# Graph attention and a two-expert feed-forward: group order, scattered rows, weight split and result loads rearranged

## The edit

- x2 itself is transposed for the logits and scattered straight from `x_all`, whose rows now carry an id, the root and the first choice; the copies in `pay` go. The mean is taken out by centred weights (`centre` times w1, w2 and gate_w on TensorE), and the root is applied to the logits, in silu's scale and in the product of the two halves.
- The rest of the split weights is a TensorE product with minus the rounded part, added in PSUM; ScalarE copies it out in place of VectorE's subtraction.
- The first groups are written out as a list of steps per engine in place of the iterations; later groups use a loop of another order. Ranks take the two choices as separate products.
- The destination of each result row is worked out per tile on VectorE (`dest`). 12 row buffers and 36 result buffers replace 28 of each.
- A chunk of results waits only for tiles that the chunk before it did not wait for, is laid out with both choices side by side, and is loaded in halves.
- 16 products on TensorE at the start (`keep_warm`).

```diff
-            def scatter(g, slot):
-                wait(pool, pos_done, g + 1)
-                wait(pool, pay1_done, g + 1)
+            def scatter(g):
+                pool.wait_ge(pos_done, g + 1)
+                pool.wait_ge(first_done, g + 1)
...
-                                ap=pos[:, slot, k, q:q + 1].bitcast(U32), axis=0),
-                            in_=pay[:, slot, k, q, :], in_offset=None,
+                                ap=pos[:, g, k, q:q + 1].bitcast(U32), axis=0),
+                            in_=x_all[:, g * Q + q, :], in_offset=None,
...
-                pe.wait_ge(pay0_done, g + 1)
+            def x2_transposed(g):
+                pe.wait_ge(x2_done, g + 1)
                 wait(pe, h2T_copied, g)
+                wait(pe, w12_lo_done, WEIGHTS_AT_X2T[g])
                 for q in range(Q):
-                    last = nc.tensor.transpose(h2T_ps[:, q * N:(q + 1) * N], pay[:, g % PAYS, 0, q, 0:D], ident[:, :])
+                    last = nc.tensor.transpose(h2T_ps[:, q * N:(q + 1) * N], x_all[:, g * Q + q, 0:D], ident[:, :])
...
+            def weights_centred(e):
+                pe.wait_ge(w12_in[e % S], 32 + e // S * 32)
...
+                nc.tensor.matmul(h2T_ps[:, :], centre[:, :], w12_raw[:, e % S, :],
+                                 start=True, stop=False, skip_group_check=True).then_inc(w12_centred, 1)
+            def weights_less_rounded(e):
+                pe.wait_ge(w12_hi_done, e + 1)
+                nc.tensor.matmul(h2T_ps[:, :], minus[:, :], w12_split[:, e * W:e * W + 2 * H],
+                                 start=False, stop=True, skip_group_check=True).then_inc(w12_rest, 1)
...
+            def body(it):                          # TensorE
+                do(p_transposed, it - 2)
+                do(z_of_rows, it - 1)
+                do(weights_less_rounded, it - 2)
+                do(projected, it - 1)
+                do(h_transposed, it)
+                do(x2_transposed, it - 3)
+                do(rest_of_group, it - 5)
+                do(attended, it - 2)
+                do(ranks, it - 4)
+                do(logits, it - 3)
+                do(weights_centred, it - 1)
+                do(z_of_columns, it)
+
+            h_transposed(0)
+            z_of_columns(0)
+            z_of_rows(0)
+            projected(0)
+            h_transposed(1)
+            weights_centred(0)
+            projected(1)
...
-                for k in range(K):
-                    sp.dma_start(res[:, c % RES, k, 0:blocks(c) * D].rearrange("p (b d) -> p b d", b=blocks(c)),
-                                 res_v[:, k, STARTS[c]:ENDS[c], :]).then_inc(res_in[c % RES][k], 16)
+                for half, (b, end) in enumerate(halves(c)):
+                    sp.dma_start(res[:, c % RES, b:end, :, :], res_v[:, STARTS[c] + b:STARTS[c] + end, :, :])\
+                        .then_inc(res_in[c % RES][half], 16)
...
-                wait(sp, y_out[j], trip * 16)
-                sp.dma_start(rows_at(n, 0, ROW), rows_dram[bass.ds(first, P), :]).then_inc(rows_in[j], 16)
+                wait(sp, hid_done, n - V + 1)
+                sp.dma_start(rows_at(n, 0, ROW), rows_dram[bass.ds(first, P), :]).then_inc(rows_in[n % V], 16)
```

More of the change, by code:

```diff
@@ L289, in gnn_moe_kernel @@
         hid_done = sem("hid_done")
+        dest_done = sem("dest_done")
         hidT_done = sem("hidT_done")
@@ L308, in blocks, with do, root @@
             return ENDS[c] - STARTS[c]
-        def iterations(body):
-            for it in range(-2, GROUPS + 2):
-                body(it, it % 2)
+        def do(stage, g):
+            if valid(g, GROUPS):
+                stage(g)
+        def root(stage, k):
+            if valid(k, len(ROOTS)):
+                stage(k)
         def tiles(body, first):
@@ L321, in rows_at @@
         def rows_at(n, first, last):
[L322 to L323 removed]
+            return rows[:, n % V, first:last]
         def y_at(n):
[L326 to L327 removed]
+            return y[:, n % U, :]
         def table_at(early, table, n):
@@ L512, in _, with h_transposed @@
             last.then_inc(wa_step, 1)
+            keep_warm(WARM[1])
             pe.wait_ge(wa_copied, 2)
-            def normalised_transposed(g):
-                pe.wait_ge(pay0_done, g + 1)
+            def h_transposed(g):
+                for q in range(Q):
+                    pe.wait_ge(h_done, g * Q + q + 1)
+                    if q == 0:
+                        wait(pe, hT_copied, g)
+                    last = nc.tensor.transpose(hT_ps[:, q * N:(q + 1) * N], h[:, q * D:(q + 1) * D], ident[:, :])
+                last.then_inc(hT_done, 1)
@@ new lines, in projected, with p_transposed @@
+            def projected(g):
+                pe.wait_ge(hT_copied, g + 1)
+                wait(pe, wh_copied, g)
+                for q in range(Q):
+                    last = nc.tensor.matmul(wh_ps[:, q * D:(q + 1) * D], hT[:, q * N:(q + 1) * N], gw[:, :],
+                                            start=True, stop=True)
+                last.then_inc(wh_done, 1)
+            def p_transposed(g):
+                for q in range(Q):
+                    pe.wait_ge(prob_done, g * Q + q + 1)
+                    if q == 0:
+                        wait(pe, pT_copied, g)
+                    last = nc.tensor.transpose(pT_ps[:, q * N:(q + 1) * N], prob[:, q * N:(q + 1) * N], ident[:, :])
+                last.then_inc(pT_done, 1)
@@ new lines, in attended @@
+            def attended(g):
+                pe.wait_ge(pT_copied, g + 1)
+                pe.wait_ge(wh_copied, g + 1)
+                wait(pe, v_done, g)
+                for q in range(Q):
+                    last = nc.tensor.matmul(o_ps[:, q * D:(q + 1) * D], probT[:, q * N:(q + 1) * N],
+                                            wh[:, g % 2, q * D:(q + 1) * D], start=True, stop=True)
+                last.then_inc(o_done, 1)
+            def x2_transposed(g):
+                pe.wait_ge(x2_done, g + 1)
@@ new lines, in _ @@
+            gate_weights_centred()
+            x2_transposed(0)
+            attended(1)
+            logits(0)
+            projected(2)
+            weights_centred(2)
+            h_transposed(3)
+            ranks(0)
+            p_transposed(2)
+            weights_less_rounded(2)
+            z_of_columns(3)
+            z_of_rows(3)
+            x2_transposed(1)
+            attended(2)
+            h_transposed(4)
+            rest_of_group(0)
+            projected(3)
+            logits(1)
@@ new lines, in _ @@
+            weights_centred(3)
+            z_of_columns(4)
+            z_of_rows(4)
+            ranks(1)
+            p_transposed(3)
+            weights_less_rounded(3)
+            projected(4)
+            h_transposed(5)
+            x2_transposed(2)
+            attended(3)
+            weights_centred(4)
+            logits(2)
+            z_of_columns(5)
+            p_transposed(4)
+            z_of_rows(5)
+            rest_of_group(1)
+            ranks(2)
+            weights_less_rounded(4)
@@ new lines, in _ @@
+            projected(5)
+            x2_transposed(3)
+            h_transposed(6)
+            attended(4)
+            weights_centred(5)
+            z_of_columns(6)
+            logits(3)
+            for it in range(7, GROUPS + 1):
+                body(it)
+            p_transposed(GROUPS - 1)
+            weights_less_rounded(E - 1)
+            x2_transposed(GROUPS - 2)
+            rest_of_group(GROUPS - 4)
+            attended(GROUPS - 1)
+            early_experts_spread()
+            load_expert(0)
@@ L678, in _ @@
+            tile(-2)
+            ranks(GROUPS - 3)
+            logits(GROUPS - 2)
+            pe.wait_ge(w12_lo_done, E)
+            tile(-1)
+            x2_transposed(GROUPS - 1)
+            rest_of_group(GROUPS - 3)
+            ranks(GROUPS - 2)
+            tile(0)
+            logits(GROUPS - 1)
             tile(1)
-            normalised_transposed(GROUPS - 1)
+            rest_of_group(GROUPS - 2)
             tile(2)
-            logits(GROUPS - 1)
-            rest_of_group(GROUPS - 2)
+            ranks(GROUPS - 1)
@@ new lines, in root_exp, with normalised @@
+            def root_exp(k):
+                act.wait_ge(ln_done, k + 1)
+                if k > 0:
+                    gx, g2 = ROOTS[k - 1]
+                    if gx is not None:
+                        act.wait_ge(x_rstd_done, gx + 1)
+                    if g2 is not None:
+                        act.wait_ge(x2_rstd_done, g2 + 1)
+                at = root_columns(k)
+                nc.scalar.activation(rs0[:, at], lnv[:, at], ACT.Exp, scale=-0.5).then_inc(rs_done, 1)
+            def normalised(g):
+                act.wait_ge(x_shift_done, g + 1)
+                wait(act, hT_done, g)
+                for q in range(Q):
+                    nc.scalar.activation(h[:, q * D:(q + 1) * D], x_all[:, g * Q + q, 0:D], ACT.Identity,
```

(406 more changed lines are left out.)

755 lines of the change are left out of this document (330 added, 425 removed).

## What the kernel has to compute

```
x  = x  + elu(softmax(mask(leaky_relu(s1 + s2), adj)) @ Wh)     # Wh = layernorm(x) @ W; s1, s2 = Wh @ a
h  = layernorm(x)
logits = h @ gate_w + gate_b                                    # 16 experts, best 2 of the softmax, renormalised
x  = x + sum over the two chosen e:  gate_e * ((silu(h @ w1[e]) * (h @ w2[e])) @ w3[e])
```

## Where the time went without the edit

| | |
|---|---|
| time, median of 3 runs (lowest to highest) | 408.0 us (405.64 to 409.4) |
| profiled execution, time / span | 408.27 us / 406.5 us |
| mean granted TensorE clock (1 is full) | 0.937 |
| busy PE / DVE / ACT / POOL | 350.3 / 308.1 / 279.0 / 272.5 us |
| chain of waits, largest shares | PE 47%, DVE 10%, issue 5%, DMA 5% |

### Its profile

One profiled execution on the slowest core, in us unless ns is written; L12 is line 12 of the kernel. 1 busy time (PEld: TensorE's weight loads), 2 busy tenths in 40 slices (PEclk: granted clock), 3 DMA queues, 4 the chain that ended last, 5 costly groups with the idle time before them and its releaser, 6 DMA issues.

```text
span 406.5 us, 10848 instructions
## 1 busy us (share of the span) xinstructions
PE 350.3 (86%) x2348; PEld 295.9 (73%) x2348; DVE 308.1 (76%) x1429; ACT 279.0 (69%) x887; POOL 272.5 (67%) x286
## 2 busy tenths in 40 slices
PE   1787788888898895889999999999999999999950
PEld 1575676676676674657887888888887888888840
DVE  4677989989999989568866666666664777777782
ACT  2389889999999986534555555555556777777740
POOL 2000477777777777777777777777777777777770
PEclk9998989889989987579999999999999999999995
DMA  7644344444831113445313333333377365756854
GB/s 213 183 143 131 117 146 138 148 137 146 256 99 55 54 49 104 110 108 138 105 55 94 107 100 105 105 104 106 100 244 260 95 198 154 228 155 171 265 145 132
DMA packets 69125, 55.92 MB, mean 138 GB/s; under 512 B 9246, under 2 KB 62630, under 8 KB 69064
## 3 DMA queue, kind: packets, MB, share of 16 engines
q1 hardware_dynamic: 60392, 38.17, 34.0%
q0 software_dynamic: 8672, 17.06, 12.4%
HBM read 32.81 MB, written 23.37 MB: 138 GB/s over the span
## 4 chain that ended last, share of the span: by engine, by line
PE 47%; DVE 10%; issue 5%; DMA 5%; ACT 3%; POOL 2%; SPq 2%; POOLq 0%; DVEq 0%; ACTq 0%
PE bank L602 20%; PE bank L575 13%; PE bank L593 6%; PE bank L583 3%; DMA rows<-dispatched_rows 3%; DMA expert_results<-y,rows 2%; PE bank L624 2%; DVE top_i L1037 1%; POOL expert_results L496 1%; DVE x_stats L1007 1%; ACT work L743 1%; PE bank L530 1%; POOL dispatched_rows L485 1%; ACT pay L800 1%; DVE x_stats L1002 1%
## 5 line engine op out<-in xcount | busy, mean ns | idle before, releaser
L485 POOL DMA_INDIRECT dispatched_rows<-pay,pos x128 | 128.9, 1007 | 80.3 <-DVE pos L847 41.6
L602 PE MATMUL bank<-w_split,xT_hi 128*128 x286 | 126.3, 442 | 1.7 <-DVE xT_lo L936 1.7
L926 DVE TENSOR_TENSOR hid<-silu,bank 128x256 f32<-128x256 f32 x143 | 60.2, 421 | 61.5 <-ACT silu L710 60.4
L710 ACT ACTIVATE silu<-bank 128x256 f32<-128x256 f32 x143 | 54.8, 383 | 69.9 <-PE bank L602 69.3
L496 POOL DMA_INDIRECT expert_results<-y,rows x83 | 82.2, 990 | 25.3 <-issue 18.9
L575 PE MATMUL bank<-w3s,hidT 128*128 x572 | 87.6, 276 | 0.8 <-DVE end_i L1100 0.6
L575 PEld LDWEIGHTS bank<-w3s,hidT 128*128 128x128 f32 x572 | 75.0, 191 | 14.3 <-issue 1.7
L496 POOL DMA_INDIRECT expert_results<-spare x60 | 59.3, 989 | 18.3 <-issue 14.6
L602 PEld LDWEIGHTS bank<-w_split,xT_hi 128*128 128x128 f32 x286 | 54.8, 192 | 8.7 <-issue 2.3
L602 PE MATMUL bank<-w_split,xT_lo 128*128 x143 | 56.6, 396 | 0.0
L593 PE MATMUL bank<-ident,hid 128*128 128x128 f32 x286 | 55.0, 274 | 1.3 <-DVE hid L926 0.7
(11 more groups left out here) (148 smaller groups left out, 642.3 us busy)
## 6 DMA issues: line engine op xcount, KB each, us to landing
work<-expert_results SPq DMA_DIRECT2D x14, 512.0 KB, 4.3
rows<-dispatched_rows SPq DMA_DIRECT2D x83, 66.0 KB, 1.9
x_all<-in_x SPq DMA_DIRECT2D x16, 256.0 KB, 3.5
work<-in_adj SPq DMA_DIRECT2D x16, 256.0 KB, 3.0
w_split<-in_L_ffn_w SPq DMA_DIRECT2D x32, 128.0 KB
spare<-dispatched_rows SPq DMA_DIRECT2D x60, 66.0 KB, 1.9
out<-x_all SPq DMA_DIRECT2D x7, 512.0 KB
w3s<-in_L_ffn_w SPq DMA_DIRECT2D x16, 128.0 KB
```

The costliest lines, as they stand in the source:

```text
L485: nc.gpsimd.indirect_dma_start(out=rows_dram, out_offset=bass.IndirectOffsetOnAxis(ap=pos[:, slot, k, q:q + 1].bitcast(U32), axis=0), in_= ...
L602: last = nc.tensor.matmul(mlp_ps[n % 2][:, :], rows_part[:, n % 2, :], w[:, w_part:w_part + 2 * H], start=(k == 0), stop=(k == 2))
L710: nc.scalar.activation(silu[:, n % 2, :], mlp_ps[n % 2][:, 0:H], ACT.Silu).then_inc(silu_done, 1)
L926: nc.vector.tensor_tensor(hid[:, n % 2, :], silu[:, n % 2, :], mlp_ps[n % 2][:, H:2 * H], ALU.mult)\
```

## Measured

Change in run time: -3.4%.

The kernel took 393.52 us, median of 4 runs (392.84 to 393.68), against 407.03 us before (405.64 to 409.4, 4 runs): a ratio of 0.9659 with a 95% interval of 0.9607 to 0.9711. The profiled execution's span fell from 406.5 to 391.7 us, by 14.8 us.

What follows compares the result with a forecast made beforehand. The prediction took GpSimd's unbroken queue of 271 indirect transfers as the bound: first scatter near 34 us, 34 + 352 + 10 gives a 396 us span, the time about 1.5 us above it; 397 us predicted, range 389 to 405.

Steps and rivals of the forecast that it cites:

- has to leave the groups earlier too: TensorE fills the tile stage, about 185 to 391 us, so the kernel gains only if TensorE also leaves the groups earlier.
- The queue sets the end, not TensorE: GpSimd's 271 indirect transfers, about 1.30 us each, never wait for data after the first; what counts is the first's start.
- First scatter near 34 us: GpSimd's first row scatter, before at 44.52 us: 7 us from group 0's x2 to positions, 2 us saved ahead of x2.
- 352 us for the queue: GpSimd's 271 indirect transfers, their number unchanged, were to take 352 us after the first scatter's start.
- The rest of the sum: End of the kernel: 10 us of span after GpSimd's queue, and the time about 1.5 us above the span.
- TensorE near its limit: In the groups, TensorE gains about 2.2 us per group on some 7.7 us busy; a group every 8.5 to 9 us.
- The 35 us that I charged for the new products: Added TensorE load in the groups, in the slower case: 16 x 2.2 = 35 us.
- the rows said: Profile rows for TensorE's new products per expert: two f32 passes of 0.63 us and an fp32r product near 0.5 us.
- The first groups: Groups were to keep up with GpSimd: one every 8.5 to 9 us, against about 10.5 us for a group's eight scatters.
- The slower side: TensorE paces groups at over 10 us each, tiles end later, about 413 us; slower by over 1% had chance 0.07.

## Looking back

### Why the prediction was right, and where it missed

The prediction of 397 us rested on GpSimd's queue; the kernel took 393.5 us. The main cause is shown: GpSimd issues 271 indirect transfers one behind the other, this queue runs to the end both before and after with no gap longer than 1.04 us, and the change starts it at 32.43 us in place of 44.52 us. That is 12.1 us of the 14.8 us by which the span fell; the other 2.7 us are a shorter queue. With the first scatter held back by 9.3 us and nothing else changed, the kernel took 403.0 us, 9.5 us more.

The gain had a condition, which the prediction named (TensorE "has to leave the groups earlier too"): the results must be there when GpSimd comes to send them. Before, GpSimd sent the last eight tiles' results only 2.4 to 4.1 us after they were copied out, so behind the old tiles a queue 12.1 us earlier would have run into missing results. After the change the last copy ends 19.4 us earlier, at 372.8 us. No run put the early queue behind the old tiles, so this half is read from the traces.

- *The queue sets the end, not TensorE.* Right. TensorE started its third layer 25.7 us earlier, more than the queue could use: it stood still until the last groups' rows were scattered (2.85 us at 202 us, and 9.30 us with the scatter held back), and at the end its last result was copied out 8.7 us before GpSimd's last issue. With 5.3 us more of TensorE work in the tiles the kernel took 394.0 us. The Trainium skill ("DMA: Bandwidth & Descriptors", section "SWDGE vs HWDGE vs iDMA") says of a DMA issued from GpSimd that "a Q7 core runs C++ to compute the descriptor bytes", that is, one of GpSimd's own cores does that work. The trace agrees in that a transfer of 128 rows mostly holds GpSimd for 0.96 us, with 0.30 us of issue ahead of it.
- *First scatter near 34 us: 7 us behind x2 and 2 us saved ahead of it.* Close: 7.0 us from group 0's x2 to its positions, and 3.7 us saved ahead of x2, 1.6 us better in all. The prediction did not split this between the shorter way and the new order. The runs did: with the same operations in the later groups' loop the first scatter came at 41.45 us, so 3.1 us are what the new operations and that loop give together, and 9.0 us are the order written out for the first groups. The 16 products at the start are in both; without them the scatter came 0.7 us later. In the loop, group 0's positions wait behind group 1's x2 and other younger steps (38.86 against 32.14 us), and the first choice comes last.
- *352 us for the queue.* The term was mis-sized by 2.9 us: it took 349.1 us from first to last issue, about 2.7 us less than in the kernel before. The row scatters took 126.9 us in place of 128.9, the result scatters 140.1 in place of 141.5, with 0.7 us more waiting. The 2.0 us of the row scatters are the long ones: 14 took 1.22 to 1.46 us before, 8 after, most others 0.96 us. In both traces every one of the long ones was issued 0.06 to 0.3 us after VectorE began an operation on 128x512 elements whose two tensors both lie in SBUF (0.69 us), and the change has two of these per group in place of three. No run moved such an operation, so the cause is read from the traces; that the result scatters were 1.4 us shorter stays open. The rest of the sum held: 10.2 us from the last transfer to the end of the span for 10, and 1.8 us outside the span for 1.5.
- *TensorE near its limit, a group every 8.5 to 9 us.* Wrong in size: the later groups came every 7.7 to 8.3 us (positions at 96.43, 104.71, 112.80, 120.93, 128.66 us), where before the positions came every 9.3 us on average. The 35 us that I charged for the new products came out as 5.8 us more busy time over the whole kernel. The new products cost what the rows said (two passes of 0.63 us and one of 0.55 us per expert), but two products of 0.29 us per group that added the gate's bias went, and others got shorter: the products of the attention with Wh took 284 ns each in place of 341 between 50 and 150 us. The granted clock was 1.00 in each 25 us from 25 to 125 us, where before it was 0.86 to 0.93. The clock alone does not explain the shorter products, as others (`wa_rep` with the transposed h) took 275 ns in both kernels; what does explain them stays open. The section on the clock gate in "TensorE: Matmul & The Clock Gate" of the Trainium skill says that the throttled state is the default and activity releases it; the trace agrees, TensorE being busy 23.1 to 24.7 of each 25 us in that stretch, against 19.6 to 21.8 before.
- *The first groups.* The prediction took it that they would keep GpSimd fed. They did, but only just: positions came at 32.14, 42.52, 53.01 and 64.17 us, intervals of 10.4 to 11.2 us and not the 8.5 to 9 us expected, where GpSimd took 10.7, 10.2 and 11.0 us for the eight transfers of each of the first three groups. Its waits for VectorE add up to about 0.8 us more than plain issue. That is the price of the written-out order: in the later groups' loop from the start the first positions came every 7.8 us, but the first of all 6.7 us later.
- *The slower side*, TensorE pacing the groups at over 10 us each and ending the tiles later at about 413 us, did not come about: the groups came faster than before, not slower.

### What to carry to other kernels

An engine whose busy share is 67% can be the bottleneck: look whether its idle time falls into equal small pieces that the issue of its transfers explains, and add up its queue from first issue to last. When such a queue runs unbroken, ask what its first entry waits for, and order the first item's steps on every engine ahead of younger items, even where the steady loop does well later. An engine freed 25 us earlier gains nothing behind a queue that has not moved. Nor does an earlier queue gain more than the distance by which its inputs run ahead of it: measure this distance at the last entries (2.4 to 4.1 us here before, 7.2 to 8.7 us after).

### What the runs showed of the hardware that was not expected

The 16 products at the start changed how long group 0's first products took: the two-pass product of 512 columns at 10.7 us took 2.07 us without them, and 1.13 us at 12.2 us with them; the same product took 1.02 us at 18.4 us in the kernel without them. There TensorE was busy for 1.67 of the first 8 us and stood idle for 2.16 us ahead of group 0's transposes; with the extra products it was busy for 4.71 of those 8 us and idle for 0.41 us. A factor of two fits the two clock levels, 1.2 and 2.4 GHz, but the windows' granted clock reads 1.00 in both kernels over that stretch, so near the start durations tell more than that row. The 16 products are worth 0.7 us of the first scatter's start.

A row scatter becomes longer when it is issued during certain VectorE operations. Two cases, VectorE's operation and GpSimd's transfer, from the kernel before and the kernel after:

```profile
80.25 0.69 DVE L1087 TENSOR_TENSOR w_split<-w_split 128x512 fp32r<-128x512 f32 x1
80.38 1.39 POOL L485 DMA_INDIRECT dispatched_rows<-pay,pos  x1 [0.30 <-issue]
```

```profile
80.67 0.69 DVE L1212 SCALAR_TENSOR_TENSOR work<-work,x_all 128x512 f32<-128x512 f32 x1
80.96 1.23 POOL L527 DMA_INDIRECT dispatched_rows<-x_all,pos  x1 [0.30 <-issue]
```

Both tensors that these operations read lie in SBUF. The later in such an operation the transfer is issued, the less it grows: 1.46 us at 0.06 us after the operation's start, 1.34 to 1.36 at 0.16, 1.22 to 1.25 at 0.3, 1.08 to 1.09 at 0.43. So all of them end about 1.5 us after the operation began, as if held until 0.55 us into it. The five transfers in each trace that were issued in the same part of an operation of that length which reads one tensor from a PSUM bank took 0.95 to 0.96 us.
